# Five engine orders planned anew for a two-layer image kernel, and which strips go to which engine

## The chip, the cores and the metric

One Trainium2 chip. The program runs on all 8 of its cores at once, without communication: each core computes 4 of the 32 images. The metric is the device time of the slowest core, in microseconds (us).

Each core has five engines that run at the same time, each through its own list of instructions and strictly in the order of that list: TensorE (PE, matrix multiply; PEld is its weight load), VectorE (DVE), ScalarE (ACT), GpSimd (POOL) and SyncE (SP), which here issues every DMA. One engine waits for another through semaphores: an instruction at the head of a list that waits holds up all that is queued behind it, even what would be ready.

## The reference, cut to what matters

```python
def reference(x, W_v, W_a, b_a, W_o, b_o, w):          # x: (32, 56, 56, 96) float32
    x = x + attention(_gn(x), W_v, W_a, b_a, W_o, b_o)  # layer 1
    return x + depthwise3x3(_gn(x), sign(clip(w)))      # layer 2, padding SAME

def attention(x, W_v, W_a, b_a, W_o, b_o):              # 12 heads of 8 channels, 3x3 windows, stride 2
    v = x @ W_v                                         # and its 3x3 windows, v_un: (b, 12, 784, 9, 8)
    a = mean_2x2(x) @ W_a + b_a                         # 9x9 logits for each head and window
    a = softmax(a * 8 ** -0.5, axis=-1)
    out = einsum('bnpqk,bnpkd->bnpqd', a, v_un)         # 9 results for each window
    y = fold(out)                                       # overlapping windows are summed on the 56x56 grid
    return y @ W_o + b_o
```

`_gn` is a group norm without scale, over 32 groups of 3 channels and all pixels of an image.

## The kernel before, in words

**Layout.** An image stands channels by pixels, 96 partitions by 56 rows of 56. A core has images 0 to 3, and an image's attention is done in two halves (rows). Images 1, 2 and 3 are "own" images, done one after the other. Image 0 is shared out: its values and its softmax weights are made first and written out to memory (stashed), and a third of its heads is added to the lanes 96 to 127 of each own image's work, so that all 128 partitions are busy. Image 0 is put together at the end; it is then called image 4 and is the last one.

**Layer 1, for each half of an image.** Step names are those of the orders; `kind:image.half.piece` is one step.

- `inr` (ScalarE) takes in a transposed strip of an image; `ga0r`, `sq0`, `gb0r`, `pnorm` and `normed` (L626 on ScalarE) make the norm; `pa` and `pb` (L579, L588) pool 2x2.
- `log` (TensorE) and `logr` (L626 on ScalarE, L630 on VectorE): the logits, in nine pieces. `V` and `Vr` (L635, L637): the values, in four pieces.
- The softmax, in three passes: `max` (VectorE, L1086), `sub` (L596), `exp` (ScalarE, L976), `sum` and `inv` (VectorE), `up` (ScalarE), `mul` (L604). The weights are then split into two float16 parts: `high` is a cast (L635 on ScalarE, L637 on VectorE), `low` a subtraction (L613). `sub`, `mul` and `low` are on GpSimd or VectorE, piece by piece.
- `stack` (SyncE, L742 and L747) copies the parts of an own image to where TensorE reads them, six DMAs for each part. For image 0 `stash` (L756) writes them to memory, and `xstack` (L772, L778) brings a third of them back for each own image. `xval` brings its values.
- Then come the 32 pairs of terms of the half, numbered 0 to 31 for the first and 32 to 63 for the second: `bcast` (TensorE, L1208) spreads the weights over the lanes of their heads, `product` (VectorE, L1111) multiplies them with shifted values, and `add` (TensorE, L1226) multiplies the product by W_o and adds it up. A pair is added with two matmuls of 392 columns (float32) unless `pre` (GpSimd, L885) has added its two halves first, which leaves one. There are four product buffers and two `bcast` banks, so a product waits for its `bcast` and for the `add` four pairs back, and a `bcast` for the product two pairs back.
- `yout` and `rout` (ScalarE) take the sums out.

**Layer 2, in seven strips of 8 rows for each image.** After the second norm (`ga1`, `sq1`, `gb1`, `rim` at L715 on ScalarE) each strip is done by one of three engines:

- TensorE: `conv` (L1250 the residual, L1253 nine matmuls by diagonal weights) and a `join` that adds the bank to the image;
- VectorE: `ctr` (ScalarE, L1012) and eight `tap` (L1121);
- GpSimd: `pctr` (ScalarE), and eight pairs of `signed` (ScalarE, L1027) and `ptap` (POOL, L892). There are two buffers of `signed`.

Then `out` (TensorE, L1165) transposes a strip back, `outr` (ScalarE) takes it out and `store` (SyncE) writes it.

**What sets the order.** Five strings, SYNC (L85), TENSOR (L95), SCALAR (L143), VECTOR (L175) and GPSIMD (L213), list every step of each engine. A planner made them offline; neither it nor its prices are in the file. Which engine does a `high`, `low`, `sub`, `logr`, `Vr` or strip is written in them too, by the string in which the step stands. `steps_of` (L237) only reads them, and the waits are worked out from them: a step waits for the steps whose results it needs or whose buffer it takes, wherever these stand. The rules that matter here:

```python
def pre_add(i, g):
    after(pool, ("product", i, g))
...
def product(i, g):
...
    after(dve, ("bcast", i, g), add_of(*neighbour(i, g, -PRODUCTS)))
...
def stash(i, h, p):
    after(sp, *(passes("low", i, h) if p else each("high", i, h, n=THIRDS)))
...
def second_part(eng, ins, engine, step):
    after(eng, ("high", i, h, k // THIRDS), moved(*half_before(i, h), 1))
```

`stack` waits as `stash` does, for all three `high` of its half (part 0) or all its `low` (part 1). `moved` in the last rule: a half's `low` takes the buffer of the half before it (for the second half of image 1, that is the second half of image 0), so it waits until that one's DMA has landed. The halves of the first two images come in the order 0.0, 1.0, 0.1, 1.1.

## Time and profile before

| | |
|---|---|
| runs | 500.31, 500.81, 503.64 us; median 500.81 us |
| the profiled run | 501.41 us, of which its slowest core's span is 499.6 us (core 2) |
| spans of the 8 cores | 494.6 to 499.6 us |
| TensorE busy | 461.7 us (92%) |
| VectorE busy | 442.5 us (89%) |
| GpSimd busy | 378.6 us (76%) |
| ScalarE busy | 288.1 us (58%) |

How to read the rows below. Times in us count from the start of the span. A row of the timeline is: start, duration, engine, line, operation, output<-inputs with their shapes, and how many instructions in a row were put together (x4); what stands in brackets is how long the engine had waited ahead of it, and for whom. Durations of several put together include the gaps between them. `part` is the buffer of the two float16 parts, `att` the weights, `bc` the banks of `bcast`, `prod` the product buffers, `home` an image, `side` and `acc` further banks of TensorE.

### The profile page before, as it was taken

Reading aid. Unit: us, or ns where it says so; the run is one execution under the profiler, and the core shown is the slowest. Engines: PE = TensorE matmul, PEld = TensorE weight load, DVE = VectorE, ACT = ScalarE, POOL = GpSimd, SP = SyncE. Lnnn points to the kernel's source line nnn. Section 1 sums busy time; section 2 is a strip of 40 time slices with the busy share of each in tenths; the row PEclk is TensorE's granted clock in tenths of the full one; section 3 lists DMA queues with packets and bytes.
Section 4 is the critical chain, followed back from the end, with each engine's and each line's share of the span. In section 5 each row is a group of like instructions: output and inputs, shape, how many; then the busy total and the mean of one; then the engine's idle time right before and its main releaser. Section 6 shows DMA issues by size and latency. Waiting matters only on the chain.

```text
span 499.6 us, 6214 instructions; the slowest of 8 cores (494.6 to 499.6 us)
## 1 busy us (share of the span) xinstructions
PE 461.7 (92%) x1906; PEld 258.1 (52%) x1906; DVE 442.5 (89%) x490; ACT 288.1 (58%) x462; POOL 378.6 (76%) x324
## 2 busy tenths in 40 slices
PE   5899897997998999999999989999999999999983
PEld 3765654553543455444554545555546554454542
DVE  4489996899896899999888999999999999985993
ACT  4789985991543775655655353416216533159884
POOL 5357995697779598589779989868757956727895
PEclk9899997999998999999999999999999999999997
DMA  7614374400378704205340065006810000000122
GB/s 159 190 31 113 98 196 109 114 28 0 65 86 115 114 6 101 52 0 50 60 97 1 1 101 135 28 0 99 159 25 14 14 16 28 16 0 14 56 69 83
DMA packets 23736, 33.00 MB, mean 66 GB/s; under 512 B 3368, under 2 KB 22112, under 8 KB 23672
## 3 DMA queue, kind: packets, MB, share of 16 engines
q1 hardware_dynamic: 23704, 32.62, 31.6%
q8 instruction: 15, 0.25, 0.2%
q14 instruction: 17, 0.14, 0.1%
HBM read 11.82 MB, written 9.49 MB: 43 GB/s over the span
## 4 chain that ended last, share of the span: by engine, by line
PE 52%; POOL 16%; DVE 11%; issue 9%; ACT 5%; DMA 4%; SPq 1%; POOLq 0%; ACTq 0%; DVEq 0%
PE acc L1226 24%; PE bc L1208 11%; POOL home L892 7%; PE side L1184 4%; DVE prod L1111 4%; PE side L1192 3%; POOL part L613 3%; PE acc L1224 3%; DMA part_stash<-part 3%; POOL att L604 2%; PE bc L1184 2%; PE acc L1274 2%; DVE top L1092 2%; PE side L1157 2%; POOL prod L885 2%
## 5 line engine op out<-in xcount | busy, mean ns | idle before, releaser
L1226 PE MATMUL acc<-prod,wo 128*128 128x392 f32 x524 | 196.2, 497 | 2.3 <-POOL prod L885 2.3
L1111 DVE TENSOR_TENSOR prod<-bc,VAL 128x784 f32<-128x784 f32 x192 | 180.2, 962 | 15.0 <-PE bc L1208 11.0
L885 POOL TENSOR_TENSOR prod<-prod 128x392 f32<-128x392 f32 x122 | 126.8, 1050 | 55.9 <-DVE prod L1111 55.7
L1226 PEld LDWEIGHTS acc<-prod,wo 128*128 128x128 f32 x524 | 96.3, 190 | 61.8 <-POOL prod L885 10.7
L1208 PE MATMUL bc<-stack,sel 128*128 128x392 f16 x432 | 100.6, 337 | 10.1 <-DVE prod L1111 9.0
L1208 PEld LDWEIGHTS bc<-stack,sel 128*128 128x128 f16 x432 | 39.7, 98 | 77.3 <-DVE prod L1111 30.0
L1121 DVE SCALAR_TENSOR_TENSOR strip<-XP,taps,strip 96x448 f32<-96x448 f32 x98 | 66.5, 678 | 7.2 <-ACT strip L1012 6.1
L613 POOL TENSOR_TENSOR part<-att,part 108x1260 f16<-108x1260 f32 (+3 forms) x24 | 62.9, 2633 | 6.7 <-ACT part L635 3.1
L626 ACT ACTIVATE att<-side,ba 108x392 f32<-108x392 f32 (+1 forms) x48 | 45.1, 981 | 28.6 <-PE side L1184 27.5
L892 POOL TENSOR_TENSOR home<-home,signed 96x448 f32<-96x448 f32 x48 | 54.9, 1146 | 7.5 <-ACT signed L1027 3.9
L604 POOL TENSOR_TENSOR att<-att,top 108x504 f32<-108x504 f32 (+3 forms) x28 | 47.3, 1705 | 8.2 <-ACT top L981 7.9
L596 POOL TENSOR_TENSOR att<-att,top 108x1260 f32<-108x1260 f32 (+3 forms) x29 | 52.1, 1813 | 1.1 <-DVE top L1086 1.1
L1184 PE MATMUL side<-pooled,wa 96*108 96x392 f32 (+1 forms) x108 | 46.6, 531 | 4.0 <-ACT att L626 3.2
L635 ACT ACTIVATE part<-att 108x1260 f16<-108x1260 f32 (+1 forms) x15 | 35.6, 2381 | 9.2 <-POOL att L604 8.6
L976 ACT ACTIVATE att<-att 108x1260 f32<-108x1260 f32 (+1 forms) x24 | 29.0, 1216 | 13.4 <-POOL att L596 12.0
L1086 DVE TENSOR_REDUCE top<-att 108x140 f32<-108x1260 f32 (+1 forms) x24 | 33.1, 1410 | 1.1 <-ACT att L626 1.1
L1092 DVE TENSOR_REDUCE top<-att 108x140 f32<-108x1260 f32 (+1 forms) x24 | 33.5, 1404 | 0.6 <-ACT att L976 0.6
L1274 PEld LDWEIGHTS acc<-idn 96*96 96x96 f32 x268 | 30.6, 172 | 5.5 <-issue 5.5
L1274 PE MATMUL acc<-idn 96*96 96x112 f32 x268 | 32.7, 270 | 0.0
L1192 PE MATMUL side<-XN,wv 96*96 96x392 f32 (+1 forms) x64 | 28.1, 542 | 2.1 <-DVE VAL L637 1.2
L1184 PEld LDWEIGHTS side<-pooled,wa 96*108 96x108 f32 x108 | 18.0, 181 | 19.5 <-ACT att L626 9.0
L1027 ACT ACTIVATE signed<-XP,taps 96x448 f32<-96x448 f32 x32 | 21.0, 662 | 12.1 <-POOL home L892 11.9
(119 smaller groups left out, 581.6 us busy)
## 6 DMA issues: line engine op xcount, KB each, us to landing
tok_in<-in_x SPq DMA_DIRECT2D x35, 168.0 KB, 3.7
stack<-part SPq DMA_DIRECT2D x18, 275.3 KB
out<-tok_out SPq DMA_DIRECT2D x28, 168.0 KB, 2.1
stack<-part SPq DMA_DIRECT2D x18, 256.9 KB
part_stash<-part SPq DMA_DIRECT2D x6, 275.3 KB
stack<-part_stash SPq DMA_DIRECT2D x6, 275.3 KB
part_stash<-part SPq DMA_DIRECT2D x6, 256.9 KB
stack<-part_stash SPq DMA_DIRECT2D x6, 256.9 KB
```

What stands on the lines that cost most here:

```text
L596: ins.tensor_tensor(att[b][:, c, :], att[b][:, c, :], over_taps(top[b][:, c]), ALU.subtract).then_inc(done(engine, step), 1)
L604: ins.tensor_tensor(att[b][:, c, :], att[b][:, c, :], over_taps(top[b][:, c]), ALU.mult).then_inc(done(engine, step), 1)
L613: ins.tensor_tensor(low, a4(i, h)[:, :, r], high, ALU.subtract).then_inc(done(engine, step), 1)
L626: ins = nc.scalar.activation(to, source, ACT.Identity, scale=1.0 if scale is None else scale, bias=bias)
L885: nc.gpsimd.tensor_tensor(p[:, 0, :], p[:, 0, :], p[:, 1, :], ALU.add).then_inc(done("gpsimd", ("pre",)), 1)
L892: nc.gpsimd.tensor_tensor(y, y, signed[:, pool_taps.index((i, part, n)) % 2, :, :], ALU.add).then_inc(done("gpsimd", ("ptap",)), 1)
L1111: nc.vector.tensor_tensor(prod[:, slot_no(i, g) % PRODUCTS, :, :].rearrange("c a (i j) -> c a i j", j=WIN), b, v, ALU.mult).then_inc(done( ...
L1121: nc.vector.scalar_tensor_tensor(home(i)[:, rows_of_strip(part), :] if last else y, around(i, part, t), sg[:, t:t + 1], y, ALU.mult, ALU.a ...
L1184: nc.tensor.matmul(bank[0:QN, 0:ROWS[h] * WIN], wa[:, k, :, :], pooled[:, 0:ROWS[h], :], start=True, stop=True).then_inc(done("tensor", (" ...
L1208: last = nc.tensor.matmul(banks(i, g)[0:LANES, a, 0:UNIT], sel[:, which, :], stack[h][:, qi, ki * TAPS + kj, si:si + HALF, sj:sj + WIN], s ...
L1226: last = nc.tensor.matmul(acc[0:LANES, 0:UNIT], wo[:, :], prod[:, slot_no(i, g) % PRODUCTS, a, :], start=False, stop=s == LAST[c] and a == ...
L1274: nc.tensor.matmul(bank[0:CH, 0:moving.shape[-1]], idn[0:CH, 0:CH], moving, start=True, stop=True).then_inc(done("tensor", ("warm",)), 1)
```

## The change

Only the five strings change; every function stays. The same steps run, but for these, which are counted from the strings:

- Strips: strip 4.4 (the last image) moves from VectorE to TensorE, which then has three of that image (4.1, 4.3, 4.4), and strip 1.2 moves from GpSimd to VectorE, so GpSimd keeps five (2.2, 3.2, 3.5, 4.2, 4.5). A strip on TensorE is three `conv` steps, which go from 12 to 15. `tap` stays at 144; `ptap` and `signed` go from 48 to 40.
- `pre` goes from 122 to 129: image 1 has 29 for 25 (its first half 15 for 11), image 2 43 for 42, image 3 57 for 55. `add` then has 7 matmuls of 392 columns fewer.
- Conversions: `high` on VectorE goes from 9 to 1, on ScalarE from 15 to 23; `logr` on ScalarE from 60 to 52, on VectorE from 12 to 20; `Vr` on ScalarE from 22 to 23; `rim` on ScalarE from 3 to 5; on VectorE `sub` goes from 7 to 9, `low` from 12 to 11, `normed` from 1 to 2.
- `warm` (matmuls on nothing that the result needs) goes from 151 to 219.
- All else keeps its engine, and stands elsewhere in its list.

The diff, cut to the stretches that the prediction speaks of:

```diff
 SYNC = """
...
-load:3.1 load:3.6 vstash:0.0 load:3.0 load:3.4 load:4.1 xval:1.0 load:4.5 load:4.4 stash:0.0.0 load:4.0 stash:0.0.1
-xstack:1.0.0 vstash:0.1 xstack:1.0.1 stack:1.0.0-1 load:4.6 xval:1.1 load:4.2-3 stash:0.1.0-1 xstack:1.1.0-1
...
+load:3.1 xval:1.0 load:3.2 load:3.6 load:3.0 load:3.4 stash:0.0.0 vstash:0.1 load:4.1 load:4.0 xstack:1.0.0
+stash:0.0.1 xval:1.1 xstack:1.0.1 load:4.5 load:4.4 load:4.6 stack:1.0.0 load:4.2-3 stack:1.0.1 stash:0.1.0-1
...
 """
 TENSOR = """
...
-log:1.1.4 warm:0.132-133 bcast:1.0-1 log:1.1.2 log:1.1.7 bcast:1.2 in:3.2 bcast:1.3 in:3.3 add:1.0 ga0:3 bcast:1.4-5
...
-ga1:3 warm:3.4-5 ow:4.6 ow:4.5 warm:3.6-12 gb1:3 warm:3.13-14 ow:4.3 out:2.6 warm:3.15-16 ow:4.4 conv:3.3.0 ga1:4
-conv:3.3.1 conv:3.1.0 gb1:4 conv:3.1.1-2 out:3.0 out:3.2 conv:3.3.2 out:3.1 out:2.5 conv:4.1.0 out:3.4 out:3.3
-conv:4.1.1 conv:4.3.0 out:3.6 out:3.5 conv:4.3.1 out:4.0 conv:4.3.2 out:4.2 conv:4.1.2 out:4.4 out:4.3 out:4.1 out:4.6
-out:4.5
...
+warm:0.169-175 log:1.1.1 warm:0.176-177 log:1.1.8 warm:0.178-201 log:1.1.6 bcast:1.0-1 log:1.1.5 log:1.1.4 log:1.1.2
...
+ga1:3 warm:3.4-5 ow:4.6 ow:4.5 warm:3.6-12 gb1:3 warm:3.13-14 ow:4.4 out:2.6 warm:3.15-16 ow:4.3 conv:3.1.0 conv:3.3.0
+ga1:4 conv:3.1.1-2 gb1:4 out:3.4 conv:3.3.1 out:3.0-1 conv:3.3.2 conv:4.1.0 out:3.6 out:3.2 conv:4.1.1 out:3.3 out:2.5
+conv:4.1.2 conv:4.4.0 out:3.5 conv:4.4.1-2 out:4.6 out:4.1 conv:4.3.0 out:4.2 out:4.4 conv:4.3.1 out:4.0 conv:4.3.2
+out:4.5 out:4.3
 """
 SCALAR = """
...
-pnorm:0.0 inr:1.3 inr:1.2 logr:0.0.2 logr:0.0.4 logr:0.0.8 logr:0.0.7 inr:2.2 ga0r:1 sq0:1.1 inr:2.3 sq0:1.0 Vr:0.0.2
-exp:0.0.0 gb0r:1 exp:0.0.1 inr:2.5 inr:2.1 exp:0.0.2 pnorm:1.0 up:0.0.0-1 inr:2.6 logr:1.0.0 logr:1.0.2 logr:1.0.1
-logr:1.0.4 up:0.0.2 inr:2.0 logr:1.0.5 logr:1.0.8 logr:1.0.6-7 inr:2.4 normed:1.0 ga0r:2 inr:3.1 inr:3.5 sq0:2.0-1
-inr:3.4 high:0.0.2 exp:1.0.2 exp:1.0.0 normed:0.1 inr:3.0 gb0r:2 pnorm:0.1 exp:1.0.1 up:1.0.2 Vr:0.1.2 Vr:0.1.0-1
-up:1.0.0 Vr:0.1.3 normed:1.1 up:1.0.1 logr:0.1.5 logr:0.1.3-4 high:1.0.1 logr:0.1.1 logr:0.1.6 logr:0.1.2 logr:0.1.8
...
-high:2.1.2 ga1r:1 sq1:1.0-1 logr:3.1.4-5 logr:3.1.3 high:3.0.1 gb1r:1 logr:3.1.1 yout:2.0.0 rim:1.1 signed:1.2.0-1
...
-oadd:4.6 oadd:4.5 gb1r:3 oadd:4.3 outr:2.6 pctr:3.2 signed:3.2.0 pctr:3.5 signed:3.2.1 oadd:4.4 signed:3.2.2 ctr:3.0
-signed:3.2.3 ga1r:4 signed:3.2.4 sq1:4.0 signed:3.2.5 sq1:4.1 signed:3.2.6 ctr:3.4 gb1r:4 signed:3.2.7 ctr:3.6
-signed:3.5.0 rim:4.0 signed:3.5.1 pctr:4.2 signed:3.5.2 outr:3.2 outr:3.0 signed:3.5.3-4 join:3.3 signed:3.5.5
-outr:2.5 outr:3.1 signed:3.5.6 pctr:4.5 signed:3.5.7 ctr:4.0 signed:4.2.0 outr:3.3 signed:4.2.1 outr:3.4 signed:4.2.2
...
+inr:1.6 inr:1.3 logr:0.0.2 logr:0.0.1 logr:0.0.6 logr:0.0.8 Vr:0.0.0 Vr:0.0.2-3 Vr:0.0.1 inr:1.2 ga0r:1 inr:2.3
+sq0:1.0 inr:2.1 exp:0.0.1 exp:0.0.0 sq0:1.1 inr:2.5 gb0r:1 exp:0.0.2 up:0.0.0-1 inr:2.2 inr:2.6 normed:1.0 pnorm:1.0
+inr:2.4 inr:2.0 logr:1.0.0 logr:1.0.2 logr:1.0.1 up:0.0.2 high:0.0.0-1 logr:1.0.7 Vr:1.0.2 normed:0.1 high:0.0.2
+Vr:0.1.0 Vr:0.1.2 Vr:0.1.1 exp:1.0.0 ga0r:2 Vr:0.1.3 sq0:2.0-1 inr:3.1 exp:1.0.2 normed:1.1 inr:3.0 gb0r:2 pnorm:0.1
+exp:1.0.1 up:1.0.2 logr:0.1.0 up:1.0.0 high:1.0.2 high:1.0.0 up:1.0.1 logr:0.1.6 logr:0.1.2 logr:0.1.8 logr:0.1.7
+inr:3.5 inr:3.4 inr:3.6 high:1.0.1 exp:0.1.1 pnorm:1.1 exp:0.1.2 inr:3.3 inr:3.2 normed:2.0 ga0r:3 sq0:3.1 logr:1.1.0
...
+oadd:4.6 oadd:4.5 gb1r:3 oadd:4.4 outr:2.6 ctr:3.0 ctr:3.4 signed:3.2.0 pctr:3.2 pctr:3.5 signed:3.2.1 oadd:4.3
+signed:3.2.2-5 ga1r:4 sq1:4.0-1 signed:3.2.6 ctr:3.6 gb1r:4 signed:3.2.7 outr:3.4 signed:3.5.0 rim:4.0 signed:3.5.1
+pctr:4.2 signed:3.5.2 outr:3.1 outr:3.0 signed:3.5.3 ctr:4.6 signed:3.5.4 ctr:4.0 signed:3.5.5 outr:3.6 signed:3.5.6
+outr:3.2 join:3.3 signed:3.5.7 rim:4.1 signed:4.2.0 outr:2.5 signed:4.2.1 pctr:4.5 signed:4.2.2 outr:3.3
...
 """
 VECTOR = """
...
-max:0.0.2 Vr:0.0.3 sum:0.0.0-1 inv:0.0.0-1 sum:0.0.2 mul:0.0.2 inv:0.0.2 Vr:0.0.1 mul:0.0.3 logr:1.0.3 mul:0.0.8
-high:0.0.0-1 low:0.0.0 max:1.0.0 max:1.0.2 max:1.0.1 sub:1.0.6 Vr:1.0.0 sub:1.0.7 low:0.0.1 sub:1.0.2 Vr:1.0.1
-Vr:1.0.3 low:0.0.7 Vr:1.0.2 sum:1.0.2 pb:0.1 inv:1.0.2 sum:1.0.0-1 inv:1.0.0-1 mul:1.0.1 logr:0.1.0 high:1.0.2
-high:1.0.0 low:1.0.7 low:1.0.0 low:1.0.3 low:1.0.1 low:1.0.5-6 pb:1.1 max:0.1.1 max:0.1.0 max:0.1.2 sub:0.1.0
-logr:1.1.1 sum:0.1.1 sum:0.1.0 inv:0.1.1 sum:0.1.2 product:1.0-1 inv:0.1.0 product:1.2-3 max:1.1.1 product:1.4-5
-high:0.1.0 low:0.1.3 product:1.6-7 sum:1.1.1 product:1.8 inv:1.1.1 product:1.9 max:1.1.2 max:1.1.0 product:1.10-12
...
-product:3.61 tap:2.5.1 product:3.62 tap:2.5.2 product:3.63 tap:2.5.3-7 tap:2.6.0-7 rim:3.0-1 tap:3.0.0-7 tap:3.4.0-1
-tap:3.6.0 tap:3.4.2 tap:3.6.1 tap:3.4.3 tap:3.6.2 tap:3.4.4 tap:3.6.3 join:3.1 tap:3.4.5 rim:4.1 tap:3.4.6 tap:3.6.4
-tap:3.4.7 tap:3.6.5-7 tap:4.0.0-4 tap:4.4.0 tap:4.0.5 tap:4.4.1 tap:4.0.6 tap:4.4.2 tap:4.0.7 tap:4.4.3-4 tap:4.6.0
-tap:4.4.5 tap:4.6.1 tap:4.4.6 join:4.3 tap:4.4.7 tap:4.6.2-3 join:4.1 tap:4.6.4-7
...
+sub:0.0.1 max:0.0.2 sum:0.0.1 sum:0.0.0 inv:0.0.1 inv:0.0.0 pb:1.0 sum:0.0.2 pa:0.1 inv:0.0.2 mul:0.0.1 logr:1.0.4
+logr:1.0.6 logr:1.0.5 logr:1.0.8 logr:1.0.3 Vr:1.0.0-1 low:0.0.0 max:1.0.0 max:1.0.2 Vr:1.0.3 sub:1.0.0 low:0.0.7
+sub:1.0.7 max:1.0.1 low:0.0.3 sub:1.0.3 sum:1.0.2 Vr:1.1.0 inv:1.0.2 Vr:1.1.3 sum:1.0.0 mul:1.0.6 inv:1.0.0 Vr:1.1.1
+sum:1.0.1 logr:0.1.5 logr:0.1.3 inv:1.0.1 logr:0.1.4 logr:0.1.1 low:1.0.0 mul:1.0.3 max:0.1.1 max:0.1.0 max:0.1.2
+pb:1.1 sub:0.1.6 Vr:1.1.2 sum:0.1.1-2 low:1.0.1 inv:0.1.1 pa:2.0 inv:0.1.2 sub:0.1.0 mul:0.1.3 sum:0.1.0 logr:1.1.1
+inv:0.1.0 low:0.1.6 product:1.0-3 max:1.1.1-2 product:1.4-5 sub:1.1.6 product:1.6-7 sub:1.1.3 product:1.8-9 sum:1.1.2
...
+tap:2.6.0-7 rim:3.0-1 tap:3.0.0 tap:3.4.0 tap:3.0.1 tap:3.4.1 tap:3.0.2 tap:3.4.2 tap:3.0.3 tap:3.4.3 tap:3.0.4
+tap:3.4.4 tap:3.0.5 tap:3.4.5 tap:3.0.6 tap:3.4.6 tap:3.0.7 tap:3.4.7 join:3.1 tap:3.6.0-7 tap:4.0.0-6 tap:4.6.0
+tap:4.0.7 join:4.1 tap:4.6.1-7 join:4.4 join:4.3
 """
 GPSIMD = """
...
-pa:2.0 norm0:2 sub:0.1.3 sub:0.1.6 mul:0.1.3 pre:1.0 pb:2.0 pre:1.1 mul:0.1.0 sub:1.1.3 pa:2.1 pre:1.6 low:0.1.0
-mul:1.1.3 sub:1.1.6 sub:1.1.0 mul:0.1.6 low:0.1.6 pre:1.17 pre:1.16 mul:1.1.6 pre:1.18 pre:1.20 mul:1.1.0 pre:1.21-22
-low:1.1.3 low:1.1.0 pre:1.26 pb:2.1 pa:3.0 pre:1.29 sub:2.0.0 sub:2.0.3 sub:2.0.6 pre:1.32-33 low:2.0.0 pre:1.34
...
-pre:2.16 centre:1 pre:2.19 low:3.0.3 ptap:1.2.0 pre:2.22 ptap:1.2.1 low:3.0.0 pre:2.24-25 ptap:1.2.2 sub:3.1.0
...
-sub:3.1.3 pre:2.40 sub:3.1.6 pre:2.42-43 pre:2.45 low:3.1.0 pre:2.47 pre:2.49 mul:3.1.3 pre:2.50-52 low:3.1.3
...
+low:1.0.7-8 low:1.0.6 low:1.0.2 mul:1.0.4-5 sub:0.1.3 low:1.0.3-4 norm0:2 low:1.0.5 mul:0.1.6 low:0.1.3 pre:1.1 pb:2.0
+mul:0.1.0 pa:2.1 pre:1.4-5 pre:1.7 low:0.1.0 pre:1.9-11 mul:1.1.3 sub:1.1.0 pre:1.13 low:1.1.3 mul:1.1.6 pre:1.15
+mul:1.1.0 low:1.1.0 pre:1.22 pre:1.20-21 sub:2.0.0 pre:1.24 sub:2.0.3 pre:1.26 sub:2.0.6 pre:1.28 pb:2.1 pa:3.0
...
+edge:4.0 pre:2.16 pre:2.18-21 pre:2.24 sub:3.1.0 pre:2.25-26 sub:3.1.3 pre:2.29 pre:2.28 pre:2.30 mul:3.1.0 pre:2.32
...
 """
```

## Rows read from the trace of the kernel before

**Rows 1.** The page: the chain that ended last, its share by engine.
```profile
PE 52%; POOL 16%; DVE 11%; issue 9%; ACT 5%; DMA 4%; SPq 1%; POOLq 0%; ACTq 0%; DVEq 0%
```

**Rows 2.** Windows: stretch, length, busy PE, PEld, DVE, ACT, POOL; clock, DMA share, GB/s.
```profile
101.00:173.00 72.00, 65.61 (x230) 34.39 (x229) 62.46 (x56) 37.74 (x55) 59.42 (x31) 0.98 0.48 69
173.00:438.00 265.00, 257.73 (x984) 138.60 (x983) 256.09 (x289) 124.53 (x183) 208.82 (x174) 1.00 0.25 48
438.00:499.60 61.60, 51.73 (x208) 26.54 (x206) 44.49 (x68) 46.33 (x88) 41.96 (x45) 0.95 0.15 45
```

**Rows 3.** Timeline of TensorE: the first `bcast` of the kernel.
```profile
99.74 0.85 PE L1208 MATMUL bc<-stack,sel 128*128 128x392 f16 x4
```

**Rows 4.** Timeline of SyncE: the first stack, a stash, and an xstack that waits for it.
```profile
80.31 0.86 SPq L742 DMA_DIRECT2D stack<-part  x1
...
131.09 6.59 SPq L756 DMA_DIRECT2D part_stash<-part  x6
...
149.16 0.29 SPq L772 DMA_DIRECT2D stack<-part_stash  x1
```

**Rows 5.** Timeline of ScalarE, 42 to 81 us: logr, inr, Vr, high.
```profile
42.58 3.34 ACT L626 ACTIVATE att<-bc,ba 108x420 f32<-108x420 f32 x4
...
50.23 0.58 ACT L929 ACTIVATE home<-side 96x448 f32<-96x448 f32 x1
...
67.41 0.91 ACT L635 ACTIVATE VAL<-side 96x392 f32<-96x392 f32 x2
...
77.76 2.47 ACT L635 ACTIVATE part<-att 108x1260 f16<-108x1260 f32 x1 [2.31 <-POOL att L604]
```

**Rows 6.** Timeline of VectorE: the first products, a cast, products from 1.32.
```profile
101.02 1.85 DVE L1111 TENSOR_TENSOR prod<-bc,VAL 128x784 f32<-128x784 f32 x2
...
141.03 3.05 DVE L637 CAST part<-att 108x1260 f16<-108x1260 f32 x1
...
173.12 1.86 DVE L1111 TENSOR_TENSOR prod<-bc,VAL 128x784 f32<-128x784 f32 x2 [1.37 <-PE bc L1208]
```

**Rows 7.** VectorE by line and shape, 101 to 173 us: busy, mean ns.
```profile
L637 DVE CAST part<-att 108x1260 f16<-108x1260 f32 x3 | 7.2, 2397 | 0.0
```

**Rows 8.** VectorE by line and shape, 173 to 438 us.
```profile
L1121 DVE SCALAR_TENSOR_TENSOR strip<-XP,taps,strip 96x448 f32<-96x448 f32 x73 | 49.4, 677 | 1.3 <-ACT strip L1012 0.9
...
L596 DVE TENSOR_TENSOR att<-att,top 108x1008 f32<-108x1008 f32 x1 | 4.1, 4066 | 0.0
...
L613 DVE TENSOR_TENSOR part<-att,part 108x1260 f16<-108x1260 f32 x1 | 3.0, 3047 | 0.0
```

**Rows 9.** The page, costliest groups: the adds and ptaps of the whole run.
```profile
L1226 PE MATMUL acc<-prod,wo 128*128 128x392 f32 x524 | 196.2, 497 | 2.3 <-POOL prod L885 2.3
...
L892 POOL TENSOR_TENSOR home<-home,signed 96x448 f32<-96x448 f32 x48 | 54.9, 1146 | 7.5 <-ACT signed L1027 3.9
```

**Rows 10.** Timeline of GpSimd, 138 to 145 us: pre-adds.
```profile
138.54 1.98 POOL L885 TENSOR_TENSOR prod<-prod 128x392 f32<-128x392 f32 x2
...
142.82 1.98 POOL L885 TENSOR_TENSOR prod<-prod 128x392 f32<-128x392 f32 x1
```

**Rows 11.** Timeline of GpSimd in the tail: the 32 ptaps of images 3 and 4.
```profile
451.99 6.24 POOL L892 TENSOR_TENSOR home<-home,signed 96x448 f32<-96x448 f32 x5 [1.43 <-ACT signed L1027]
...
464.70 30.72 POOL L892 TENSOR_TENSOR home<-home,signed 96x448 f32<-96x448 f32 x24
```

**Rows 12.** Timeline of TensorE in the tail: conv rows and the last out.
```profile
452.55 2.42 PE L1253 MATMUL bc<-XP,diag 96*96 96x448 f32 x6
...
495.56 0.87 PE L1165 MATMUL side<-idn,home 96*112 96x96 f32 x4 [2.95 <-POOL home L892]
```

**Rows 13.** Timeline of ScalarE in the tail: sq1, ctr and rim of image 4.
```profile
456.35 1.59 ACT L969 ACTIVATE squared<-home,stats 96x1568 uint8<-96x1568 f32 x1
...
460.64 0.71 ACT L1012 ACTIVATE acc<-home,centre 96x448 f32<-96x448 f32 x1
...
463.21 1.68 ACT L715 ACTIVATE att<-home,stats 96x1568 f32<-96x1568 f32 x1
```

208 lines of the change are left out of this document (105 added, 103 removed).

## The prediction, made before the changed kernel was run

> **What bounds the kernel now.** I read the page first, then busy time by windows, then the timeline of each engine around the stage borders. The chain that ended last lies on TensorE for 52%, on GpSimd for 16%, on VectorE for 11%, and 9% is issue [rows 1]: no single engine is the bound, a chain that changes engines is. The windows say why. The span has four stages: a preparation up to the first `bcast` at 99.74 and the first product at 101.02 [rows 3, 6]; the first half of image 1, up to product 1.32 at 173.12 [rows 6]; the body; and from 438 on a tail of layer 2. In the body TensorE is busy 257.7 of 265 us and VectorE 256.1 [rows 2]: both are full, and work saved on one alone gives little. In the first half of image 1 neither is full (65.6 and 62.5 of 72); in the tail GpSimd works without a break on one chain, 24 `ptap` in 30.72 us, or 1.28 each, and TensorE waits 2.95 us for it just before its last `out` [rows 11, 12]. So a stage can be later or shorter by itself, and I cost the change stage by stage, from the profiled run: 501.41 us, 0.1% over the median of 500.81.
>
> **(A) The preparation: the first product comes later, +13.7.** It waits for `bcast` 1.0, that for the stack of half 1.0, and this for the last `high` of 1.0, which is `high:1.0.1` on ScalarE in both orders. Now it ends at 77.76 + 2.47 = 80.23 and the first stack DMA is issued at 80.31 [rows 4, 5]; from there to the `bcast` at 99.74 are 19.4 us of issuing and landing. The change doesn't touch that distance, so what counts is when `high:1.0.1` ends.
>
> First by count, over all that stands ahead of it in SCALAR: four more `high` (0.0.0, 0.0.1, 1.0.2, 1.0.0) at 2.47, which are 9.9; four more `Vr` at 0.46, 1.8; one more `inr` at 0.58; two `logr` fewer, at 3.34/4 = 0.84, 1.7 [rows 5]. Net +10.6 of work. Then by order, walking both lists: the three `Vr` of 0.0 that came from VectorE or from behind stand ahead of the first exps, `normed:1.0` and two `inr` ahead of `logr:1.0.0`, which so starts 6.1 later; `high:0.0.0-1` come ahead of `logr:1.0.7`; on VectorE the last `max` of 1.0 now stands behind `low:0.0.7`, which waits for `high:0.0.2`, and I have it 8.6 later, hence `exp:1.0.1` 7.8 later. The two `high` between it and `high:1.0.1` add 4.9, one `inr` and a rearranged set of `logr` the rest: 94.2 against 80.2, +14. I take the walk, less 0.3 for idle time in front of the stack: first product at 114.7. Bounds: +10.6 if all waits stay as they are less what idle ScalarE has (it waits 2.31 just ahead of this cast [rows 5]), so +8 at least; +17 if the late casts delay the stack's second part as well. What is meant to hide this is that VectorE loses the casts of this stage. But VectorE wasn't what the stack waited for; the last cast on ScalarE was.
>
> **(B) First half of image 1: most of (A) is won back, +4 at product 1.32.** Image 0's second half shares this stage, and its work is now partly done ahead of it, in the time that (A) lost. VectorE has 62.5 us of work here [rows 2]. Of it go the three casts, 7.2 [rows 7], and one `low`, 3.0 [rows 8]; one `sum`, two `sub` (up to 4.07 each [rows 8], on part of the rows less) and two `logr` come, about +7.7. VectorE's work is then 60 us: 114.7 + 60 + 2 of idle = 177 against 173.12, or +4. Whether it can run so densely hangs on a wait: `low:1.1.3` on GpSimd must find part 1 of 0.1 landed. Its stash is issued at 131.09 and lands with the next reader at 149.16, 18 us from the first issue and 11.5 after the last [rows 4]; behind that `low` in GpSimd's list stand `pre:1.15` and what follows, and so `add` and the products. With the stash issued at about 132.3, `low:1.1.3` starts at 147 if the landing takes as long, and product 1.32 comes at 181 (+8); in half that landing, at 176 (+3). +4 is nearer to the walk without the wait, since the riders' DMAs ahead of it are fewer then.
>
> **(C) Body: +1.** To VectorE come eight `tap` of strip 1.2 at 0.677, 5.4; three `low` at 3.05, 9.1; one `normed`, 1.2; eight taps of strip 4.4 lie in the tail. From it go one `sub`, 4.07 [rows 8], and a `sum`, two `inv`, a `logr`, a `Vr`, a cast and a `rim`, together 7.9, which like the `normed` I estimate from the same lines' groups in this profile: +3.5 to +4. From TensorE go 3 matmuls behind product 1.32 (7 in all) at 0.497 [rows 9]; with the gaps ahead of them I count 0.66: -2. GpSimd loses eight `ptap` at 1.146, 9.2 [rows 9], and takes three `pre` at 1.0 [rows 10]; it has 208.8 of 265 [rows 2] and isn't the bound here. VectorE at 256.1 + 3.5 of 265 still fits, so the pace stays TensorE's and VectorE's in turns: between -2 and +3.5, taken as +1.
>
> **(D) Tail: +4.** GpSimd's 32 `ptap` stay 32, at 1.28 [rows 11]. They start later: `ctr:3.0` and `ctr:3.4` (0.71 each) now stand ahead of the `pctr` that frees the first [rows 13], +1.3; both `sq1` of image 4 (1.59 each [rows 13]) stand between the same two `signed`, where now one stands at a time, and one `signed` in store covers 1.28 of it: +1.3; `rim:4.1` (1.68 [rows 13]) goes from VectorE to ScalarE, between two `signed` of which one is in store, +0.8. The last `ptap` is then 3.4 later. On TensorE the new strip is three rows of nine matmuls, 2.42 each, plus the residual's 0.7: about 8 us [rows 12]. In the tail TensorE has 61.6 - 51.7 = 9.9 us of idle [rows 2], but only what lies behind the place of the new rows can hide them, the last 2.95 and some 1 us waits ahead of it [rows 12]. So TensorE's own list (conv 4.3.2 then `out` 4.5 and 4.3) ends about when GpSimd's does; I have the last `outr` +4.0. Without the late start, only the rim's: +1.5. VectorE's eight taps that leave are no gain, since the last `out` waits for GpSimd [rows 12].
>
> A rule of the Trainium skill can be weighed here. GpSimd's `pre` at 138.54 took 1.98 for two, but one alone took 1.98 at 142.82, beside VectorE's cast from 141.03 to 144.08; it ended 0.72 after the cast did [rows 6, 10]. The Trainium skill (SBUF — State Buffer, SBUF: two separate sides) says that GpSimd and VectorE share one pair of ports as an exclusive lock for the whole instruction, so that the loser blocks fully. By that, casts moved to ScalarE would give GpSimd back their overlaps; the trace agrees for this cast. The sum above leaves this out, since GpSimd isn't what (A) to (C) wait for.
>
> **The sum.** 501.4 + 4 + 1 + 4 = 510.4, told as 510: 1.8% over the median of 500.81.
>
> **Rivals.**
>
> *R1, no change, 502.* The order takes out of the waits what it puts on ScalarE: the first product is 8 late (A's lower bound), (B) regains all of it, since VectorE's 60 us of work in a stage of 72 leave 12 for that; in the tail TensorE's 9.9 idle us take in the conv: +1.5; the body gives -2 to +1. For it: the slack is there [rows 2]. Against it: the stage border is set by `high:1.0.1`, on one engine, and that carries a count of +10.6.
>
> *R2, faster, 494.* One mechanism, the casts: eight `high` leave VectorE, 2.4 us each in the first half of image 1 [rows 7], and with them what GpSimd loses beside them (about 1 us for one cast [rows 6, 10]). If the stack is not what bounds the preparation but VectorE and GpSimd together, the first product comes no later than now; then (B)'s window shrinks by the 2.5 of VectorE's work and some 2 of GpSimd's, 4.5, and the 7 matmuls fewer give 7 x 0.66 = 4.6 less on TensorE; the tail costs +1.5. 501.4 - 4.5 - 4.6 + 1.5 = 493.8. It decides if the first product comes by about 103. Against it: 9.9 us of casts now stand on ScalarE ahead of the very cast that it waits for.
>
> *R3, all of it is carried, 522.* Every pair behind the first `bcast` comes late by the 13.7, as `low:1.1.3` or the stash hold back GpSimd in (B): 501.4 + 13.7 + 3.5 + 4 = 522.6. For it: body and TensorE are full, so lateness at its start isn't made up later. Against it: (B)'s idle time.
>
> **How the numbers follow.** Forecast 0.50, by itself 505 to 516 (A at +10.6 with (B) at +3, to (B) at +8 with the body's +3.5). R1 0.22, R2 0.14, R3 0.14. To hold 8 in 10 the range takes in the upper half of R2's and R1's span down to 497 and R3's lower part up to 519. A difference of 1% is about what a measurement of this kernel can tell from none: faster by more (below 495.8) is most of R2, 0.12; within it, R1 with the rest of R2 and a little of the forecast's low end, less R1's upper edge, 0.24; slower, 0.64.
>
> **What would show it.** Right: the first `bcast` at about 114 and not 99.7; product 1.32 near 177; the last product (3.63) some 5 later than now; the last `ptap` 3 to 4 later than its 495.42, measured from the last product no more than before; TensorE's last waits before the final `out` gone, and conv 4.3.2 close to the end; no 1.98 us `pre` beside a cast. Wrong: a first `bcast` before 105 ((A) fails, R2); a first `bcast` at 114 with product 1.32 at 173 ((B) too dear, R1); product 1.32 beyond 184 (R3); a body shorter by more than 2, which would mean that GpSimd was its bound after all; an end set by VectorE's joins.

## The result: 522 us, 4.3% slower, and the profile after

| | before | changed |
|---|---|---|
| median of 4 runs | 500.87 us | 522.13 us (521.98 to 524.43) |
| ratio | 1 | 1.0426, 95% interval 1.0384 to 1.0468 |
| profiled run, span of its slowest core | 501.41, 499.6 us (core 2) | 522.12, 520.3 us (core 7) |
| TensorE, VectorE, GpSimd, ScalarE busy | 461.7, 442.5, 378.6, 288.1 us | 479.8, 439.7, 359.9, 296.4 us |

VectorE and GpSimd have less to do than before, and the kernel is 21 us slower: their work is not where the time went. (Of TensorE's 18 us more, the `warm` matmuls are 13.6, 32.7 against 46.3.)

To see where, I matched the instructions of each trace to the steps of the orders, by counting through them, and took the start of a step on all eight cores. The table gives the median of the cores, so it holds less chance than one core does:

```
start, us           before   changed   later   stage longer by
product 1.0          101.2     117.5    16.3     16.3  preparation
product 1.32         171.0     181.1    10.1     -6.2  first half of image 1
product 3.63         435.0     450.8    15.8     +5.7  body
last ptap (4.5.7)    492.2     510.6    18.4     +2.6  tail
```

On the two profiled cores the same four are +17.3, -9.0, +9.4 and +2.6. These cores differ from the medians where TensorE's clock fell (below): core 2 before in the first half of image 1, granted clock 0.98 [rows 2], and core 7 after in the body.

Windows of the changed kernel, core 7, of the same three stages as [rows 2] (stretch, length, busy PE, PEld, DVE, ACT, POOL, clock, DMA share, GB/s):

```profile
118.36:181.44 63.08, 59.12 (x207) 30.62 (x208) 59.30 (x58) 33.16 (x39) 53.48 (x32) 1.00 0.43 74
181.44:454.90 273.46, 260.98 (x980) 139.21 (x979) 257.04 (x294) 123.89 (x182) 193.43 (x167) 0.99 0.25 46
454.90:520.30 65.40, 59.29 (x230) 29.92 (x228) 40.12 (x60) 47.75 (x88) 41.47 (x46) 0.98 0.14 42
```

The first half of image 1 is 63.1 long against 72, but TensorE does 59.1 us in it instead of 65.6: it is short because it has less to do, not because it is denser. (On cores that kept their clock TensorE has about 64.0 there before and 59.1 to 60.1 after.) In the body, TensorE does 3.3 more than before and is idle 12.5 instead of 7.3; much of the 3.3 is a fallen clock, as shown below.

**The start.** TensorE's timeline of the changed kernel: its wait for the group matrix, and the first `bcast`, which answers to [rows 3]:

```profile
16.11 0.48 PE L1176 MATMUL side<-sums,grp 96*96 96x7 f32 x2 [4.79 <-DMA grp<-group]
...
116.02 0.85 PE L1208 MATMUL bc<-stack,sel 128*128 128x392 f16 x4 [0.89 <-issue]
```

ScalarE's and VectorE's, which answer to [rows 5, 6]: the last cast of half 1.0, the `low` that now stands ahead of the first product, the first product, and product 1.32:

```profile
95.33 2.50 ACT L635 ACTIVATE part<-att 108x1260 f16<-108x1260 f32 x1
```

```profile
116.03 2.42 DVE L613 TENSOR_TENSOR part<-att,part 108x1260 f16<-108x1260 f32 x1 [1.35 <-DMA stack<-part]
118.36 1.84 DVE L1111 TENSOR_TENSOR prod<-bc,VAL 128x784 f32<-128x784 f32 x2
...
181.44 1.86 DVE L1111 TENSOR_TENSOR prod<-bc,VAL 128x784 f32<-128x784 f32 x2
```

The last cast ends at 97.8 instead of 80.2. Two small things come on top of what was foreseen. SyncE loads the group matrix behind three more strips, so TensorE waits 4.79 us for it at 16.11, and all that follows the first norm is about 2.3 late at once. And `low:0.1.6` waits for a transfer ahead of product 1.0 on VectorE: the product starts 2.34 us after its `bcast`, 1.28 before, so 1.1 more.

**The body.** One chain stands out. Three timelines of the changed kernel, core 7, around 260 us (what stands in brackets is the wait and for whom):

```profile
258.86 2.48 ACT L635 ACTIVATE part<-att 108x1260 f16<-108x1260 f32 x1 [4.80 <-DMA stack<-part]
261.23 1.69 ACT L626 ACTIVATE att<-side,ba 108x392 f32<-108x392 f32 x2
```

```profile
262.25 2.95 PE L1184 MATMUL side<-pooled,wa 96*108 96x392 f32 x4 [3.26 <-ACT att L626]
```

```profile
258.87 1.40 DVE L637 CAST part<-att 108x1260 f16<-108x1260 f32 x1 [1.82 <-DMA stack<-part]
...
265.89 0.97 DVE L1111 TENSOR_TENSOR prod<-bc,VAL 128x784 f32<-128x784 f32 x1 [3.86 <-PE bc L1208]
```

Read from the top: ScalarE's `high:3.0.1` takes the buffer that the stack of half 2.1 is still being copied from, and waits 4.80 us for that DMA. Behind it stand `logr:3.1.5` and 3.1.7, which were ready. TensorE needs the bank that they empty for its next `log`, and waits 3.26; behind that `log` stands `bcast` 2.8, and VectorE's product waits 3.86; GpSimd's next pre-add waits 3.73 for that product. Four engines are held up by one cast. VectorE also stood 1.82 us for the same DMA itself, with `high:3.0.2`, the one cast that it kept. Before, `high:3.0.1` stood behind three of ScalarE's four `logr` of that stretch and waited for nothing.

The DMA itself is slow, most likely because transfers bunch. SyncE's timeline of the changed kernel:

```profile
239.82 0.31 SPq L772 DMA_DIRECT2D stack<-part_stash  x1
...
241.99 0.81 SPq L742 DMA_DIRECT2D stack<-part  x1
...
248.20 0.62 SPq L784 DMA_DIRECT2D VAL<-value_stash  x1
```

The riders' parts, the stack of 2.1 and the riders' values are issued in 9 us, one right after the other; the cast that waits for the stack starts at 258.86, 10.8 us after the last issue of its part. From 241 to 262 the DMA engines are 86% busy; before, the riders' parts were issued from 229.43 and the stack of 2.1 only from 243.91, and the engines were 48% busy from 243.9 to 260. No run takes the bunching away by itself. The first `log` behind the wait takes 2.95 for four instructions: TensorE's clock has fallen. By windows, core 7 and then core 0 of the same run:

```profile
262.25:266.50 4.25, 4.25 (x8) 2.15 (x9) 0.61 (x1) 4.08 (x4) 0.97 (x1) 0.50 0.07 18
...
243.27:265.89 22.62, 18.15 (x58) 9.18 (x57) 16.95 (x14) 9.78 (x11) 12.37 (x9) 0.90 0.73 104
...
243.27:265.89 22.62, 18.36 (x66) 9.30 (x65) 18.78 (x16) 10.09 (x12) 13.17 (x10) 1.00 0.75 104
```

After the wait the granted clock on core 7 is 0.50, that is the lower of the two levels, 1.2 of 2.4 GHz. Core 0 waited 3.04 us at the same place and kept 1.00. On cores 3, 5 and 7 the stretch from product 2.8 to 2.16 took 18.3 us, on the other five 15.9. A metric that takes the slowest core pays for such a fall whenever one core has it.

**The tail.** GpSimd's timeline of the changed kernel, its 32 `ptap`, which answers to [rows 11], and TensorE's, which answers to [rows 12]:

```profile
471.11 7.51 POOL L892 TENSOR_TENSOR home<-home,signed 96x448 f32<-96x448 f32 x6 [2.80 <-ACT home L1019]
481.14 1.13 POOL L892 TENSOR_TENSOR home<-home,signed 96x448 f32<-96x448 f32 x1 [2.52 <-ACT signed L1027]
...
495.63 20.11 POOL L892 TENSOR_TENSOR home<-home,signed 96x448 f32<-96x448 f32 x16 [0.51 <-ACT signed L1027]
```

```profile
511.44 2.42 PE L1253 MATMUL bc<-att,diag 96*96 96x448 f32 x6
515.88 1.06 PE L1165 MATMUL side<-idn,home 96*112 96x96 f32 x8 [2.02 <-POOL home L892]
```

The three waits in brackets are the three places at which the prediction put ScalarE's steps between `signed`: 2.80 against 1.43 (two `ctr` first), 2.52 against 1.45 in two pieces (both `sq1` together), 0.51 against none (`rim:4.1`). Together 2.95 more. TensorE still waits 2.02 for GpSimd at the end: its conv rows were done.

### The profile page after: what moved, and what is told of

Its sections match the earlier page's. It is cut to its first block and busy times, and to the rows that moved or that the text cites. A ratio compares the mean times of both kernels' runs of the same rounds, so it can differ in the third digit from the quotient of the medians.

```text
span 520.3 us, 6488 instructions; the slowest of 8 cores (514.2 to 520.3 us)
## 1 busy us (share of the span) xinstructions
PE 479.8 (92%) x2048; PEld 273.2 (53%) x2048; DVE 439.7 (84%) x491; ACT 296.4 (57%) x455; POOL 359.9 (69%) x321
## 5 line engine op out<-in xcount | busy, mean ns | idle before, releaser
L1226 PE MATMUL acc<-prod,wo 128*128 128x392 f32 x510 | 191.6, 497 | 1.6 <-DVE prod L1111 0.9
L885 POOL TENSOR_TENSOR prod<-prod 128x392 f32<-128x392 f32 x129 | 134.6, 1054 | 61.0 <-DVE prod L1111 60.8
L613 POOL TENSOR_TENSOR part<-att,part 108x1260 f16<-108x1260 f32 (+3 forms) x25 | 56.2, 2261 | 12.4 <-ACT part L635 7.7
L635 ACT ACTIVATE part<-att 108x1260 f16<-108x1260 f32 (+1 forms) x23 | 55.5, 2421 | 16.2 <-POOL att L604 5.9
L604 POOL TENSOR_TENSOR att<-att,top 108x1260 f32<-108x1260 f32 (+3 forms) x28 | 46.3, 1670 | 19.8 <-ACT top L981 19.8
L596 POOL TENSOR_TENSOR att<-att,top 108x1260 f32<-108x1260 f32 (+3 forms) x27 | 45.7, 1709 | 11.9 <-DVE top L1086 11.9
L892 POOL TENSOR_TENSOR home<-home,signed 96x448 f32<-96x448 f32 x40 | 45.3, 1134 | 9.7 <-ACT signed L1027 3.0
L1274 PEld LDWEIGHTS acc<-idn 96*96 96x96 f32 x404 | 44.5, 174 | 3.9 <-issue 3.9
L1274 PE MATMUL acc<-idn 96*96 96x112 f32 x404 | 46.3, 271 | 0.0
L989 ACT ACTIVATE home<-acc,bo 128x392 f32<-128x392 f32 (+1 forms) x24 | 14.9, 619 | 39.7 <-PE acc L1226 38.2
L1157 PE MATMUL side<-idn,tok_in 112*96 112x112 f32 x140 | 22.3, 306 | 6.6 <-DMA tok_in<-in_x 5.3
```

Of the source, the lines that this page charges most:

```text
L596: ins.tensor_tensor(att[b][:, c, :], att[b][:, c, :], over_taps(top[b][:, c]), ALU.subtract).then_inc(done(engine, step), 1)
L604: ins.tensor_tensor(att[b][:, c, :], att[b][:, c, :], over_taps(top[b][:, c]), ALU.mult).then_inc(done(engine, step), 1)
L613: ins.tensor_tensor(low, a4(i, h)[:, :, r], high, ALU.subtract).then_inc(done(engine, step), 1)
L635: ins = nc.scalar.activation(to, source, ACT.Identity)
L885: nc.gpsimd.tensor_tensor(p[:, 0, :], p[:, 0, :], p[:, 1, :], ALU.add).then_inc(done("gpsimd", ("pre",)), 1)
L892: nc.gpsimd.tensor_tensor(y, y, signed[:, pool_taps.index((i, part, n)) % 2, :, :], ALU.add).then_inc(done("gpsimd", ("ptap",)), 1)
```

## The experiments

Times of other chips differ by up to 0.7%, so runs are compared by their ratio to the kernel before on the same chip; the changed kernel has 1.0426. "First product" and the like are medians of the eight cores, as in the table above.

**1. The cast that waits, behind the `logr`.**

```diff
 SCALAR (changed kernel)
-... high:3.0.1 logr:3.1.5 logr:3.1.7 high:3.0.0 logr:3.1.3 logr:3.1.1 ...
+... logr:3.1.5 logr:3.1.7 logr:3.1.3 logr:3.1.1 high:3.0.1 high:3.0.0 ...
```

> The changed kernel, with the two casts high:3.0.1 and high:3.0.0 moved on ScalarE behind logr:3.1.5, 3.1.7, 3.1.3 and 3.1.1. Theory: in the changed kernel the cast waits 4.8 us for the stack DMA of half 2.1 to land, the logr behind it are late, TensorE waits 3.26 us in its list and product 2.8 then 3.86 us; so this wait goes and products from 2.8 on come 4 to 8 us earlier than in the changed kernel, the run 518 +- 1.5 against 522. Rival: the lateness is only swapped for another wait later on (TensorE and VectorE are full), then 521 to 523.

519.26 us, ratio 1.0377 (1.0341 to 1.0413). Products come at the same time as in the changed kernel up to 2.0, then 1.3 to 1.7 earlier from product 2.8 to the end; no core lost its clock there, so the slowest core gains more (span 516.1 against 520.3). The interval overlaps that of the changed kernel; the start times are the better evidence. Timeline of ScalarE with the edit, core 7: the two casts now start without waiting.

```profile
261.10 1.73 ACT L626 ACTIVATE att<-side,ba 108x392 f32<-108x392 f32 x2 [2.87 <-PE side L1184]
262.58 4.90 ACT L635 ACTIVATE part<-att 108x1260 f16<-108x1260 f32 x2
```

The chain was as read, but taking ScalarE's wait out is worth 1.6 us on a typical core, not 4 to 8. VectorE's `high:3.0.2` stayed where it was and waits for the same DMA, 0.7 to 2.2 us on the eight cores. The body stays 4 us longer than before. Windows of the first half of image 2 (product 2.0 to 2.32) on core 2, which kept its clock, before, changed, and with the edit:

```profile
233.42:291.70 58.28, 57.13 (x208) 30.23 (x207) 53.74 (x56) 31.60 (x44) 51.93 (x41) 1.00 0.27 45
...
242.21:301.44 59.23, 54.61 (x198) 28.53 (x196) 53.64 (x51) 28.59 (x39) 39.09 (x36) 1.00 0.30 45
...
242.42:300.84 58.42, 54.70 (x198) 28.53 (x196) 53.65 (x52) 28.87 (x39) 39.04 (x36) 1.00 0.31 45
```

With the edit the half is as long as before, but TensorE does 2.4 us less in it: it is idle 3.7 us, where before it was idle 1.2.

**2. The group matrix three loads earlier.** `setup:0.0` in SYNC behind `load:1.2`, as before after three loads of image 1.

> The changed kernel, with SyncE's step that loads the group matrix three strips' loads earlier (after three loads of image 1, as before). Theory: TensorE's wait of 4.8 us for it at 16.1 falls to about 2.5, all of the preparation and the first product come some 2 us earlier; the first half of image 1 gives back part of it, run 520 to 521. Rival: it is all given back there, 522.

522.22 us, ratio 1.0416 (1.0376 to 1.0455). TensorE's wait is 2.47 (core 0), `ga0r:0` 2.1 earlier, the first product 2.5, product 1.32 2.5, the last `ptap` 1.4. So the load costs what was read, and it reaches product 1.32 undiminished. The run isn't shorter, though, and its difference is within the interval: in the profiled execution four cores (0, 2, 4 and 6) lost their clock behind the wait in the body, and the slowest, core 0, is one of them.

**3. The four casts back on VectorE.**

```diff
 SCALAR (changed kernel)
-... high:0.0.0-1 ... high:1.0.2 high:1.0.0 ...
 VECTOR
-... mul:0.0.1 ... low:0.0.0 ... low:1.0.0 mul:1.0.3 ...
+... mul:0.0.1 high:0.0.0 ... high:0.0.1 low:0.0.0 ... high:1.0.2 high:1.0.0 mul:1.0.3 low:1.0.0 ...
```

> The changed kernel, with the four casts high:0.0.0, 0.0.1, 1.0.2 and 1.0.0 put back from ScalarE to VectorE. Theory A (as the prediction counted): high:1.0.1 comes 8 to 10 us earlier, the first product as well, run 516 to 519. Theory B: the softmax chain of half 1.0 is late by itself, since VectorE's inv:1.0.1 ends at 87.1 (70.9 before) and the last mul of it on GpSimd at 93.0 (77.7 before): first product only 1 to 3 us earlier, run 520 to 522.

529.49 us, ratio 1.0585 (1.0550 to 1.0620): both theories are wrong, the first product comes 6.6 *later* (124.1). GpSimd's timeline with the edit, core 7, shows one reason:

```profile
92.79 6.30 POOL L613 TENSOR_TENSOR part<-att,part 108x504 f16<-108x504 f32 x4 [3.88 <-DVE part L637]
99.05 1.64 POOL L604 TENSOR_TENSOR att<-att,top 108x504 f32<-108x504 f32 x2
```

The four `low` wait 3.88 for the cast on VectorE, and the last two `mul` of the half, which the last cast needs, stand behind them in GpSimd's list. In GpSimd's order of before these `mul` stand ahead of every `low` of the half.

**4. Experiments 1, 2 and 3 together.**

> The changed kernel with all three edits (logr ahead of the two casts, the group matrix earlier, four casts back on VectorE). If they add up: the sum of the three gains, about 513 to 517. If lateness in the preparation is mostly given back in the first half of image 1: about as the logr edit alone plus 1 to 2 us, 516 to 519.

522.78 us, ratio 1.0449 (1.0420 to 1.0477). First product 122.0, between the run with the casts back alone (124.1, less 2.1 for the matrix) and the changed kernel, and the last `ptap` at 514.0, 3.4 earlier than with the casts back alone, where experiments 1 and 2 gave 1.7 and 1.4. They add up, with experiment 3's loss in the sum.

**5. The same four casts moved to ScalarE in the kernel before, alone.** The move of experiment 3 in the other direction: `high:0.0.0-1` ahead of `logr:1.0.7`, `high:1.0.2` and `high:1.0.0` ahead of `high:1.0.1`.

> The kernel before, with only the four casts high:0.0.0, 0.0.1, 1.0.2 and 1.0.0 moved from VectorE to ScalarE, ahead of high:1.0.1. Theory A (the prediction's count: ScalarE sets the first bcast): first product 5 to 9 us later, run 505 to 510. Theory B (VectorE's softmax chain sets it, as the run with the casts put back suggests): first product 2 later to 3 earlier, run 498 to 503.

509.48 us, ratio 1.0163 (1.0138 to 1.0188). First product 8.4 later, product 1.32 8.9, product 3.63 8.8, last `ptap` 8.8. ScalarE's timeline with the edit:

```profile
82.54 7.15 ACT L635 ACTIVATE part<-att 108x1260 f16<-108x1260 f32 x3
```

The three casts now stand in one row, the last ends at 89.7, on a core where it ended at 79.9 before. Theory A: the count of the prediction (four casts at 2.47, 9.9, less idle) holds in this order. And lateness that brings no work forward is carried to the end in full.

**6. Strip 4.4 on TensorE in the kernel before, alone.** Taps and `ctr` of 4.4 out, three `conv` and a `join` in; `out:4.4` behind `out:4.6`.

> The kernel before, with only strip 4.4 moved from VectorE's taps to three conv rows on TensorE in the tail. The prediction's step (D) for TensorE: 8 us of conv against 9.9 us of idle, end 1 to 4 us later, run 501 to 505. Rival: the end is set by GpSimd's last ptap alone, run unchanged, 500 to 501.

505.82 us, ratio 1.0091 (1.0066 to 1.0115). Up to the last product as before (-0.9), then 5.1 longer to the last `ptap`, more than the 1 to 4 that I expected. It isn't TensorE's end that is late but GpSimd's. Timelines of ScalarE and GpSimd with the edit, core 6:

```profile
486.23 0.49 ACT L1036 ACTIVATE tok_out<-side 112x384 f32<-112x384 f32 x1 [2.66 <-PE side L1165]
...
491.14 0.49 ACT L1036 ACTIVATE tok_out<-side 112x384 f32<-112x384 f32 x1 [3.31 <-PE side L1165]
```

```profile
487.35 2.41 POOL L892 TENSOR_TENSOR home<-home,signed 96x448 f32<-96x448 f32 x2 [2.51 <-ACT signed L1027]
492.26 7.51 POOL L892 TENSOR_TENSOR home<-home,signed 96x448 f32<-96x448 f32 x6 [2.50 <-ACT signed L1027]
```

The conv rows make `out` late on TensorE, ScalarE's `outr` waits for it at the head of its list, and the `signed` behind it come late for GpSimd, twice 2.5 us.

**7. Seven more pre-adds in the kernel before, alone**, each where GpSimd was idle between the product's end and the add's start (1.13, 1.23, 1.31, 1.43, 2.2, 2.56, 3.21).

> The kernel before, with only seven more pre-adds (1.13, 1.23, 1.31, 1.43, 2.2, 2.56, 3.21), each put where GpSimd was idle and the product done ahead of its add. Rival R2's term: 7 matmuls fewer at 0.66, run 4 to 5 us shorter, 496. The prediction's main line: TensorE and VectorE are full in turns, so 0 to -2, 499 to 501.

502.73 us, ratio 1.0029 (1.0002 to 1.0057). From the page, the group that [rows 9] shows of before:

```profile
L1226 PE MATMUL acc<-prod,wo 128*128 128x392 f32 x510 | 192.5, 498 | 6.4 <-POOL prod L885 6.2
```

The matmuls are 3.7 us less, and the idle time just before them, for GpSimd's pre-adds, grew from 2.3 to 6.4. The saving became a wait of the same size: R2's second term is worth nothing here. (These seven are of my choice; the changed orders drop 21 pre-adds and take 28 others, four of these seven among them.)

**8 and 9. Image 1's norm ahead of image 0's softmax in the changed preparation.** In the changed kernel `logr:1.0.0` is 8.7 later than before, and ScalarE does image 0's four `Vr` and two of its `exp` ahead of the last `sq0` of image 1. Both runs move `inr:1.2`, `ga0r:1` and the `sq0` ahead, `pnorm:1.0` ahead of two `inr` and `normed:1.0`, and `pb:1.0` on VectorE; the first also puts `norm0:1` between two `sub` on GpSimd, the second leaves it and puts image 2's last two `inr` behind the first `logr` of 1.0.

> The changed kernel, with the order of the preparation alone mended, every cast left on ScalarE: image 1's last inr, its ga0r, sq0 and pooling ahead of image 0's Vr and exp, pnorm:1.0 ahead of two inr and of normed:1.0, and norm0:1 and pb:1.0 earlier. Theory: the place of image 1's norm behind image 0's softmax makes logr:1.0.0 late (+8.7 against before), so logr:1.0.0 comes 4 to 6 us earlier and the first product 3 to 6, all of it carried to the end: run 516 to 519. Rival: another wait on the way to high:1.0.1 takes its place, first product within 1 us, run 521 to 523.

> The changed kernel, with image 1's norm and pooling ahead in the preparation as in the earlier run of this kind, but with norm0:1 left in its place on GpSimd, so that no step of image 0 waits for it, and with image 2's last two inr behind the first logr of 1.0. Theory: the place of image 1's norm makes logr:1.0.0 late: it comes 2 to 5 us earlier, the first product 2 to 4, run 518 to 520 on a chip that gives 500.8 before (ratio 1.035 to 1.038). Rival: the lateness comes from what VectorE and GpSimd have to do for image 0 first, the first product moves by less than 1 us: ratio 1.041 to 1.045.

531.91 and 531.68 us, ratios 1.0607 (1.0577 to 1.0638) and 1.0611 (1.0574 to 1.0648). Not earlier: `logr:1.0.0` starts at 57.3 and 52.3 against 51.3, the first product at 126.5 and 125.1. In the first, `norm0:1` waits 4.2 us on GpSimd with image 0's `sub` behind it; in the second, `gb0r:1` waits 2.3 us on ScalarE with two `exp` behind it. Each edit put a step that waits ahead of one that was ready, so neither tests the theory that it was made for. What they show is only that each of these edits runs into another wait.

**10 and 11. The preparation exchanged.** The orders of one kernel for all steps up to its first product, those of the other behind.

> The orders of before up to the first product, the changed orders behind it (the steps that the changed kernel has done by then and the one before has not are put right behind the seam, and low:0.1.6 behind product 1.5). Theory: stages add up and lateness is carried one to one, so the preparation and the first half of image 1 no longer cost 10 us (core medians, at product 1.32), and body (+5.7) and tail (+2.6) remain: product 1.32 at 171 to 176, run 508 to 513. Rival: the changed body makes up for a late start, so that an early start is worth less than half of it: run 517 or more.

> The changed orders up to the first product, the orders of before behind it. Theory (stages add up): first product at 117, product 1.32 at 180 to 183, and from there as before, run 509 to 513. Rival (the changed body and tail are what costs): first half made up, run 500 to 505.

Start of before, rest changed: 524.14 us, ratio 1.0391 (1.0373 to 1.0408). Start changed, rest of before: 513.45 us, ratio 1.0180 (1.0161 to 1.0198).

```
start, us           before   changed   before start,    changed start,
                                       changed rest     rest of before
product 1.0          101.2     117.5      103.9            118.0
product 1.32         171.0     181.1      181.6            183.5
product 3.63         435.0     450.8      454.5            447.6
last ptap            492.2     510.6      514.2            504.8
```

(The last two columns are from a chip on which the kernel before was 0.7% slower.) The changed start costs the rest of before 1.8%, and with that rest the body is 264.1 and the tail 57.2 us long, as before: body and tail are the changed orders' own cost, not a consequence of the late start. But the start of before saves the changed rest next to nothing. With a first product at 103.9, product 1.32 still comes at 181.6: the first half then takes 77.7 us, because what the changed preparation does ahead must now be done in it. My expectation that stages add up fails for this pair: first product and product 1.32 can't be moved one by one.

**12 and 13. Strip 4.4 back on VectorE in the changed kernel.** The second run only moves `ctr:4.6` on ScalarE, from ahead of `signed:4.2.5` to behind `signed:4.5.1`.

> The changed kernel, with strip 4.4 put back from TensorE's conv rows to VectorE's taps in the tail. Theory (from the run that did this alone to the kernel before, +5): from the last product to GpSimd's last ptap 2 to 5 us less, run 517 to 520. Rival: the tail of the changed kernel is set by the order of ScalarE's ctr, sq1 and rim ahead of the signed steps, which stays: run 521 to 523.

> The changed kernel, with strip 4.4 back on VectorE as in the earlier run, and ctr:4.6 placed later on ScalarE, since it waited 3.5 us there for VectorE with the signed steps of GpSimd behind it. Theory: the tail of the changed kernel doesn't depend on where strip 4.4 is done: from the last product to GpSimd's last ptap 59.5 to 60.5 (changed kernel 59.8), ratio 1.041 to 1.045. Rival: without TensorE's three rows it is shorter, 57 to 58.5, ratio 1.036 to 1.040.

528.45 and 528.47 us, ratios 1.0472 (1.0449 to 1.0495) and 1.0533 (1.0488 to 1.0578); from the last product to the last `ptap` 63.0 and 62.9 us, against 59.8. GpSimd waits 3.49 us for `signed:4.2.5` in the first (behind `ctr:4.6`, which waits for VectorE's taps) and 3.32 for `signed:4.5.5` in the second (behind `outr:4.6`). The edit's own wait is about the whole difference both times; that the tail without conv would be shorter than the changed one isn't seen, but neither run shows it clean.

**14. Strip 1.2 back on GpSimd in the changed kernel**, eight `ptap` in its gaps instead of eight taps, 5.4 us, on VectorE.

> The changed kernel, with strip 1.2 put back from VectorE's eight taps (5.4 us) to GpSimd. Theory: VectorE's added work is the body's lateness that the logr edit left over, so products from 2.48 on come 3 to 5 us earlier, run 517 to 520. Rival: TensorE sets the pace there, 521 to 523.

526.41 us, ratio 1.0426 (1.0393 to 1.0459), the same as the changed kernel. The half in which the strip lies (product 2.32 to 3.0) took 51.5 us, and 52.0 in the run of experiment 12 on the same chip, whose orders are the changed kernel's there. VectorE's taps weren't the cause; the rival holds.

**15. Casts back on VectorE, and the last two `mul` ahead of the `low` on GpSimd.**

> The changed kernel, with the four casts put back on VectorE as in the earlier run, and mul:1.0.4 and 1.0.5 on GpSimd ahead of the four low that wait for these casts. Theory: the casts put back cost 6.6 us only because the last mul of half 1.0 stood behind those low; now the first product comes at 116 to 120 (changed kernel 117.5, casts back alone 124.1), ratio to before 1.040 to 1.050. Rival: VectorE is the late engine in any case, first product 123 or later, ratio 1.055 or more.

533.17 us, ratio 1.0639 (1.0601 to 1.0678). The last cast of 1.0 ends at 98.9 in the median, against 97.2 in the changed kernel and 103.4 with the casts back alone, so the reason given in experiment 3 is right for the cast. But the first product is at 123.8: the stack's second part waits for the last `low`, and this comes at 109 to 110 in both, 103 to 104 in the changed kernel. GpSimd's and VectorE's timelines with the edit, core 7:

```profile
105.65 3.24 POOL L864 TENSOR_TENSOR stats<-stats,numbers 96x1 f32<-96x1 f32 x1
108.85 0.79 POOL L613 TENSOR_TENSOR part<-att,part 108x252 f16<-108x252 f32 x1
```

```profile
105.61 0.98 DVE L579 TENSOR_TENSOR pc<-home 96x840 f32<-96x840 f32 x1
106.50 1.02 DVE L1098 RECIPROCAL top<-top 108x140 f32<-108x140 f32 x1
107.43 1.42 DVE L596 TENSOR_TENSOR att<-att,top 108x1260 f32<-108x1260 f32 x1
```

A GpSimd operation on 96x1 took 3.24 us and ended with VectorE's subtraction, at 108.85 to 108.89; in the changed kernel the same one took 0.19 at 103.05. These 3 us are about half of what the last `low` is late by on this core (108.85 against 103.19). The Trainium skill (SBUF — State Buffer, SBUF: two separate sides) says that a VectorE operation with two inputs in SBUF, if it started first, shuts out a GpSimd operation that reads SBUF until it ends. The `pa` and the subtraction are such operations, and the trace agrees for the end. That GpSimd didn't get in during the reciprocal between them is not explained by these rows.

## Why the prediction was wrong

**Its direction was right, its size was not**: 510 forecast, 519 as the upper end, 522 measured. The time is that of R3, but not for R3's reason. On the profiled cores the four stages add up to 20.3 us where 9.0 were forecast; of the 11.3 missed, 8.4 are (C), 3.6 (A) and 0.7 (B), and (D) gives 1.4 back.

**(A) 13.7 forecast, 17.3 measured on the profiled cores, 16.3 in the median.** The walk to the last cast held but for its start: 14 forecast, 17.6 measured, with `logr:1.0.0` 8.7 later in the median and not 6.1; 2.3 of it are the group matrix, a step that SyncE moved and that I didn't count (experiment 2). `low:0.1.6` ahead of product 1.0 is another 1.1. The count of the casts holds by itself (experiment 5: +8.4). What doesn't follow from it is that the casts are what to undo: the changed orders are built around them, and with the casts back the first product is 6.6 later (experiments 3 and 15), as the last `mul` and then the last `low` take the place of the last cast. Which order in the preparation makes up the remaining 13 us isn't settled; experiments 8 and 9 failed to test it.

**(B) 9.7 won back forecast, 9.0 measured on the profiled cores, 6.2 in the median.** The reason given for it holds: the work is done ahead. Experiment 5 shows that lateness without it isn't won back (+8.4 becomes +8.9), and experiment 10 that without the work done ahead an early start isn't worth anything. A wait of GpSimd for a DMA, for which I gave up to +8, was there, 4.7 us once in this stage, and didn't decide.

**(C) +1 forecast, +9.4 measured on the profiled cores, +5.7 in the median. This is the step that failed.** I summed instructions on VectorE and counted 3 matmuls fewer for TensorE. Two things were missing.

First, TensorE's moved steps. Lines of the changed kernel and then of the kernel before, TensorE by line and shape from product 1.32 to the end of the body (count, busy, mean ns):

```profile
L1226 PE MATMUL acc<-prod,wo 128*128 128x392 f32 x405 | 153.9, 497 | 1.3 <-DVE prod L1111 0.9 <-POOL prod L885 0.4
...
L1184 PE MATMUL side<-pooled,wa 96*108 96x392 f32 x36 | 15.9, 543 | 3.5 <-ACT att L626 3.3
...
L1192 PE MATMUL side<-XN,wv 96*96 96x448 f32 x10 | 4.6, 538 | 0.0
```

```profile
L1226 PE MATMUL acc<-prod,wo 128*128 128x392 f32 x411 | 155.0, 495 | 0.1
...
L1184 PE MATMUL side<-pooled,wa 96*108 96x392 f32 x32 | 13.0, 496 | 0.2 <-DVE att L628 0.2
...
L1192 PE MATMUL side<-XN,wv 96*96 96x448 f32 x8 | 3.7, 538 | 0.0
```

The adds give 1.1, as counted or nearly; but two `log` (four instructions) and a `V` (two) came into the body out of the first half, 2.9 us more in the one group, part of it the fallen clock, and 0.9 in the other, and ate it. What (B) won in the first half was in part only put off. Between products 1.32 and 3.63 TensorE has 261.0 us to do on core 7, on the five cores that kept their clock 257.9, and before 256.7 to 257.0 on all eight. So the moved steps are 1.0 net, where I had counted 2 less, and the clock is 3 more on core 7.

Second, the wait: a list of durations can't show that `high:3.0.1` moved ahead of `logr` that were ready, and past which transfer. Experiment 1 prices ScalarE's part of it at 1.6 in the median, more where the clock falls. VectorE's +3.5 to +4 was counted too high (255.2 to 257.0 busy on the profiled cores, +1.8, and about +0.3 on cores at full clock), and eight taps less on it change nothing (experiment 14).

In the median the 5.7 us lie in three half-images: 1.4 in the second half of image 1, where the two `log` and the `V` now stand; 1.6 in the first half of image 2, which experiment 1 takes out; and 2.5 in the second half of image 2. There TensorE has 2.0 us more to do (49.6 against 47.6 on every core), mostly adds that it didn't get to in the half before, in which it is still idle 3.7 us with experiment 1's edit instead of 1.2. What keeps it idle there, no run shows; the wait of `high:3.0.2` on VectorE is a candidate that wasn't tested. So some 4 us of the 5.7 stay without an experiment: 1.4 are argued from the moved steps, 2.5 are open.

**(D) +4 forecast, +2.6 measured to the last `ptap`.** This held within 1.5 us. The three places on ScalarE were right, +2.95 against +3.4. The conv rows hid in TensorE's idle time, which the prediction put at the edge; that they can cost 5 us where they stand ahead of an `out` that ScalarE waits for is what experiment 6 shows.

**The rivals.** R1 needed a first product at most 8 late. R2's two terms found no support when tried one by one: the casts (experiment 5) and seven pre-adds (experiment 7). Nor did GpSimd's pre-adds get faster without VectorE's casts: they take 1.054 us in the mean, 1.050 before. R3 had the right time from a full carry of 13.7 through the first half, which didn't happen.

## What to carry to other kernels

In orders written out for in-order engines, price a moved step by what it waits for and what is queued behind it, not by its duration: the cast in the body was no longer than before and held up four engines. Undoing one part of a planned order is no measure of that part, since every list is built around the others: the four casts cost 8 us when moved alone and 7 when moved back alone. And a stage that gets shorter has to be asked what it no longer does; it may have been done earlier, where time was lost, or put off to where the engines are full.

## What was not expected of the hardware

- A GpSimd operation on one element per partition took 3.24 us beside VectorE's operations, and 0.19 without (experiment 15).
- Of eight cores that waited 2.1 to 3.5 us at the same place of TensorE's list, three fell to half the granted clock (cores 3, 5 and 7, after 3.48, 3.00 and 3.26 us) and five kept it (core 0 after 3.04 us, the others after 2.1 to 2.5). The three needed 2.4 us more for the next stretch.
- Six stack transfers needed 10.8 us from their last issue to the cast that waits for them, when the riders' transfers and values were issued right around them.
